# Gated delta attention on one core: level 0 of a recursive triangular inverse rewritten, with a new order of every engine's steps

**Profiler page.** How to read it: one execution, slowest core, us unless ns; L and a number is a source line. 1 busy time by engine, 2 the same in 40 slices (tenths; PEclk the granted TensorE clock), 3 DMA queues, 4 the chain that set the end, 5 groups by cost and what they waited for, 6 DMA issues and landing times. The chain is left out here.

```text
span 7310.0 us, 97337 instructions
## 1 busy us (share of the span) xinstructions
PE 6376.8 (87%) x36802; PEld 4578.2 (63%) x36802; DVE 3963.3 (54%) x6934; ACT 2695.3 (37%) x5567; POOL 2426.2 (33%) x2928
## 2 busy tenths in 40 slices
PE   5888888888888888888789999998999899999899
PEld 3666666666666666666657777753332566766665
DVE  5666666676676676676434444426651444444322
ACT  3443443444444444444224444421555212222221
POOL 3666666666566566566300000002000001111100
PEclk8888888888888888888799999996998899999999
DMA  0000000000000000000000000000000101221200
GB/s 26 4 4 1 4 4 4 4 4 1 4 4 4 4 4 4 1 4 1 14 10 12 10 12 11 8 18 6 1 1 1 47 16 66 67 71 66 78 6 6
DMA packets 33869, 112.44 MB, mean 15 GB/s; under 512 B 4224, under 2 KB 9600, under 8 KB 33408
## 3 DMA queue, kind: packets, MB, share of 16 engines
q1 hardware_dynamic: 33408, 106.21, 4.3%
HBM read 104.10 MB, written 2.10 MB: 15 GB/s over the span
## 5 line engine op out<-in xcount | busy, mean ns | idle before, releaser
L630 POOL TENSOR_TENSOR d_kq<-d_kq,d_tot 128x256 f32<-128x256 f32 x896 | 680.4, 779 | 1166.9 <-PE d_lpd L298 1156.9
L298 PE MATMUL d_lpd<-d_kq,d_kF 128*128 128x128 f32 x3584 | 550.9, 301 | 227.4 <-POOL d_tot L632 226.3
L704 DVE COPY_PREDICATED d_MA<-d_pairs,d_lpd 128x512 f32<-128x512 int32 x448 | 397.1, 886 | 468.8 <-PE d_lpd L298 466.3
L298 PEld LDWEIGHTS d_lpd<-d_kq,d_kF 128*128 128x128 f32 x3584 | 492.6, 212 | 243.0 <-POOL d_tot L632 241.6
L555 ACT ACTIVATE d_Xs<-d_xy 128x256 f32<-128x256 f32 x384 | 147.2, 383 | 1168.1 <-PE d_xy L394 1168.1
L394 PEld LDWEIGHTS d_xy<-d_Tm,d_MA 128*128 128x128 f32 x3072 | 445.1, 213 | 206.5 <-issue 193.9
L692 DVE SCALAR_TENSOR_TENSOR d_qkv<-d_raw,d_wts,d_qkv 128x512 f32<-128x512 f32 x576 | 543.9, 945 | 28.1 <-ACT d_qkv L506 14.4
L394 PE MATMUL d_xy<-d_Tm,d_MA 128*128 128x64 f32 x3072 | 440.5, 291 | 6.7 <-ACT d_TT L520 5.2
L1634 DVE TENSOR_REDUCE r_nm<-r_rows 128x2 f32<-128x1024 f32 x256 | 302.5, 1220 | 197.5 <-PE r_rows L1489 197.2
L976 POOL TENSOR_TENSOR f1rstd<-f1var,mhalf 128x4 f32<-128x4 f32 x4 | 4.0, 1009 | 1175.5 <-DVE f1var L1001 1175.5
L1497 PE MATMUL r_cols<-r_qT,r_kT 32*128 32x512 f32 x1024 | 375.6, 668 | 14.0 <-ACT r_pT L1570 12.8
(11 more groups left out here) (395 smaller groups left out, 14145.6 us busy)
## 6 DMA issues: line engine op xcount, KB each, us to landing
e_wts<-in_w3all SPq DMA_DIRECT2D x64, 897.0 KB, 4.5
d_wts<-in_headw SPq DMA_DIRECT2D x16, 583.5 KB, 3.8
c_wqo<-in_wqo SPq DMA_DIRECT2D x32, 256.0 KB, 2.6
f3ws<-in_f3w SPq DMA_DIRECT2D x17, 384.0 KB, 8.4
f2ws<-in_f2s SPq DMA_DIRECT2D x16, 256.0 KB, 6.2
f2qs<-in_f2q SPq DMA_DIRECT2D x16, 256.0 KB, 6.9
f1ws<-in_f1w SPq DMA_DIRECT2D x8, 384.0 KB, 6.5
f0ws<-in_f0w SPq DMA_DIRECT2D x6, 384.0 KB, 5.7
```

Source lines behind the costliest of these rows:

```text
L298: last = nc.tensor.matmul(out[:, :, k], kF[:, u % 2, ch_(k)], moving[:, :, k, :, 1], start=True, stop=True)
L630: nc.gpsimd.tensor_tensor(v, v, bc(t_l[:, :, 0], 2, h), ALU.mult)
L704: nc.vector.copy_predicated(into, bc(mh(pairs[:, lv], h), 1, 2), lpd[:].rearrange("p (x m h) -> p x m h", x=2, h=h)).then_inc(masked, 1)
```

**Timings so far.**

- time, median of 3 runs (range): 7296.25 us (7283.07 to 7300.23)
- profiled execution: own time / span: 7311.82 us / 7310.0 us
- busy in the whole span: PE 87%, PEld 63%, DVE 54%, ACT 37%, POOL 33%
- changed stage: first and last start of its products (L298): 119.0 and 3585.4 us, 64 units, so about 54.2 us a unit
- 2000 to 3000 us, all of it in the stage: PE 824.92, DVE 695.65, POOL 621.67, ACT 418.99 us busy; granted clock 0.88
- one unit's period, 2000 to 2054 us: PE 44.52, DVE 38.25, POOL 34.72, ACT 22.97 us busy

**Computes.**

```python
def step(S, inp):
    q_t, k_t, v_t, g_t, b_t = inp
    S = S * jnp.exp(g_t)[..., None]
    kv = jnp.einsum('bhk,bhkv->bhv', k_t, S)
    delta = (v_t - kv) * b_t[..., None]
    S = S + k_t[..., None] * delta[..., None, :]
    return (S, jnp.einsum('bhk,bhkv->bhv', q_t * scale, S))
```

**Change tried.**

- **Level 0.** Before, one `copy_predicated` masked both halves of `lpd`, VectorE formed `TT = ident - MA`, TensorE transposed `TT` at the end of the slot, and ScalarE copied the result to `Tm` in the next. Now the key half is masked alone, TensorE transposes `MA[:, 0]` itself, and VectorE writes `Tm = ident - xy` straight from PSUM; `TT` and the query half's mask come beside it. Behind the transposes TensorE runs `products(ul, 1)`, which now waits for the second mask too.
- **TensorE's order in the slot of level 0.** Before: recurrence, products 0, a projection, chunk work, transposes, products 1, with the output projection (`Y_AT`) a slot later. Now: gate projection, recurrence, `kF` transposes, products 0, output projection, chunk work, transposes, products 1, chunk work.
- **GpSimd.** Both multiplies of `kq` in `scale` are one instruction. The levels move a slot later against `ROOT_AT`, so that the power function (L643) and its followers no longer stand right ahead of `scale(ul, 0)`; the small network's steps are spread over other slots, and the residual add is four pieces.
- **VectorE and ScalarE.** The three taps of each convolution and the polynomial steps (`horner`) are laid singly between other steps, the rounding of `qkv` becomes three instructions, the first `R` of a sequence moves to ScalarE, and the order of nearly all steps is new. The broadcasts of `a1` and `rb` (L466, L471) are transposed two slots after the slot of `BETA_AT` instead of at its end. PSUM banks, `vtok` and `eq` buffers are reassigned to suit.

The core of the diff:

```diff
@@ -169,8 +169,8 @@
-MLP_AT, HID_AT, BETA_AT, Z_AT, POLY_AT, W_AT, KQ_AT, LV_AT = 9, 10, 11, 12, 13, 14, 15, 16
-GATE_AT, KH_AT, CHUNK_AT, OUT_AT, RMS_AT, Y_AT = 18, 22, 23, 27, 28, 31
+MLP_AT, MLP2_AT, HID_AT, BETA_AT, Z_AT, POLY_AT, W_AT, KQ_AT, LV_AT = 9, 10, 11, 11, 13, 14, 15, 16, 17
+GATE_AT, KH_AT, CHUNK_AT, OUT_AT, RMS_AT, Y_AT = 17, 24, 24, 28, 29, 31
...
@@ -308,57 +308,13 @@
-                    if level and lv == 0:
-                        pe.wait_ge(kq0_ready, ul + 1)
-                        pe.wait_ge(kq1_ready, ul + 1)
-                        if ul:
-                            pe.wait_ge(masked, 7 * ul)
-                        products(ul, 0)
...
                     if level and lv:
                         pe.wait_ge(masked, 7 * ul + lv + 1)
                         if lv == 1:
                             pe.wait_ge(tm0_ready, ul + 1)
+                            pe.wait_ge(tt0_ready, ul + 1)
                         else:
                             pe.wait_ge(tm_ready, 5 * ul + lv - 1)
                             pe.wait_ge(tt_ready, 5 * ul + lv - 1)
...
+                        project(u, 0, W_Q, 0)
+                    if level and lv == 0:
+                        pe.wait_ge(kq0_ready, ul + 1)
+                        pe.wait_ge(kq1_ready, ul + 1)
+                        if ul:
+                            pe.wait_ge(masked, 7 * ul)
+                        products(ul, 0)
+                    if (u := at(g, Y_AT)) is not None:
...
+                        for j in range(NC):
+                            bank = 2 if j < 2 else 3
+                            last = nc.tensor.matmul(fr[:, bank, (j % 2) * D:(j % 2 + 1) * D], og[:, ch_(j)], wo[:, head(u) % 2], start=True, stop=True)
+                        last.then_inc(yo_mm, 1)
...
+                    if level and lv == 0:
+                        pe.wait_ge(mask0_ready, ul + 1)
+                        for j in range(NC):
+                            last = nc.tensor.transpose(xy[:, ch_(j)], MA[:, 0, ch_(j)], T.ident[:])
+                        last.then_inc(tr_mm, 1)
+                        pe.wait_ge(scaled, 7 * ul + 1)
+                        pe.wait_ge(masked, 7 * ul + 1)
+                        products(ul, 1)
                     if chunk:
...
-                    if level and lv == 0:
-                        pe.wait_ge(tt0_ready, ul + 1)
-                        for j in range(NC):
-                            last = nc.tensor.transpose(xy[:, ch_(j)], TT[:, ul % 2, ch_(j)], T.ident[:])
-                        last.then_inc(tr_mm, 1)
-                        pe.wait_ge(scaled, 7 * ul + 1)
-                        products(ul, 1)
...
@@ -510,72 +490,43 @@
-                    if level and lv == 1:
-                        act.wait_ge(tr_mm, 6 * ul + 1)
-                        nc.scalar.activation(Tm[:], xy[:], ACT.Copy).then_inc(tm0_ready, 1)
...
@@ -625,58 +603,61 @@
-                    for x in range(2):
-                        v = odd(kq[:, u % 2, x], h)
-                        nc.gpsimd.tensor_tensor(v, v, bc(t_l[:, :, 0], 2, h), ALU.mult)
+                    v = kq[:, u % 2].rearrange("p x (m two h) -> p x m two h", two=2, h=h)[:, :, :, 1]
+                    nc.gpsimd.tensor_tensor(v, v, bc(bc(t_l[:, :, 0], 2, h), 1, 2), ALU.mult)
                     nc.gpsimd.tensor_tensor(f, f, bc(t_l[:, :, 1], 2, h), ALU.mult)
                     nc.gpsimd.tensor_tensor(t_n, t_l[:, :, 0], t_l[:, :, 1], ALU.mult).then_inc(scaled, 1)
...
+                    if level and lv == 0:
+                        scale(ul, 0)
...
                     if (u := at(g, ROOT_AT)) is not None:
                         pool.wait_ge(sums_ready, u + 1)
                         ch.link(nc.gpsimd.tensor_tensor(pw[:, u % 3], st[:, u % 2], bc(half[:].to_broadcast([P, 5]), 2, NC), ALU.pow))
...
+                    if level and 1 <= lv < 6:
+                        scale(ul, lv + 1)
+                    if level and lv == 0:
+                        scale(ul, 1)
...
@@ -685,22 +666,21 @@
-                def taps(u, x):
-                    dve.wait_ge(*w_loaded(u))
-                    dve.wait_ge(evac[x], u + 1)
-                    for i in range(3):
-                        step = nc.vector.scalar_tensor_tensor(qkv[:, u % 3, x], raw[:, u % 2, x, i:i + GRP], tap(u, x, i), qkv[:, u % 3, x], ALU.mult, ALU.add)
-                        if i < 2:
-                            ch.link(step)
-                    step.then_inc(conv[x], 1)
+                def convolve(u, x, i):
+                    if i == 0:
+                        dve.wait_ge(*w_loaded(u))
+                        dve.wait_ge(evac[x], u + 1)
+                    step = nc.vector.scalar_tensor_tensor(qkv[:, u % 3, x], raw[:, u % 2, x, i:i + GRP], tap(u, x, i), qkv[:, u % 3, x], ALU.mult, ALU.add)
+                    if i < 2:
+                        ch.link(step)
+                    else:
+                        step.then_inc(conv[x], 1)
...
+                    if level and lv == 0:
+                        dve.wait_ge(p_mm, 7 * ul + 1)
+                        nc.vector.copy_predicated(odd(MA[:, 0], 1), mh(pairs[:, 0], 1), mh(lpd[:, 0:256], 1)).then_inc(mask0_ready, 1)
...
+                    if lv == 0 and level:
+                        dve.wait_ge(mask0_ready, ul + 1)
+                        nc.vector.tensor_tensor(c3(TT[:, ul % 2]), bc(T.ident[:], 1, NC), c3(MA[:, 0]), ALU.subtract).then_inc(tt0_ready, 1)
...
                     if level and lv == 0:
-                        mask(ul, 0)
-                        dve.wait_ge(masked, 7 * ul + 1)
-                        nc.vector.tensor_tensor(c3(TT[:, ul % 2]), bc(T.ident[:], 1, NC), c3(MA[:, 0]), ALU.subtract).then_inc(tt0_ready, 1)
+                    if level and lv == 0:
+                        dve.wait_ge(tr_mm, 6 * ul + 1)
+                        nc.vector.tensor_tensor(c3(Tm[:]), bc(T.ident[:], 1, NC), c3(xy[:]), ALU.subtract).then_inc(tm0_ready, 1)
...
```

More of the change, by code:

```diff
@@ L323, in _ @@
[L323 to L334, removed]
@@ L371, in _ @@
                         if u:
-                            pe.wait_ge(err_sq, u)
+                            pe.wait_ge(sums_ready, u)
                         nc.tensor.matmul(fr[:, 3, :], wsv[:], qkv[:, u % 3, 1], start=True, stop=True).then_inc(vh_mm, 1)
+                    if chunk and not (first(uc) and k == 0):
+                        if k == 0:
+                            pe.wait_ge(scaled, 7 * uc + 7)
+                        pe.wait_ge(s_ready, 4 * uc + k)
+                        nc.tensor.matmul(ca[:, 0:P], kq[:, uc % 2, 0, ch_(k)], St[:, uc % 2], start=True, stop=True).then_inc(w_mm, 1)
@@ new lines, in _ @@
+                    if (u := at(g, K_AT)) is not None:
+                        pe.wait_ge(*w_loaded(u))
+                        if u:
+                            pe.wait_ge(vtok_ready, u)
+                        project(u, 1, W_K, 0)
+                    if (u := at(g, KQ_AT)) is not None:
+                        pe.wait_ge(kF_ready, u + 1)
+                        if u >= 2:
+                            pe.wait_ge(ms_ready, u - 1)
+                        for j in range(NC):
+                            last = nc.tensor.matmul(fr[:, 2, ch_(j)], kF[:, u % 2, ch_(j)], qkv[:, u % 3, 0, ch_(j)], start=True, stop=True)
+                        last.then_inc(dg_mm, 1)
@@ new lines, in _ @@
+                    if (u := at(g, Z_AT)) is not None:
+                        pe.wait_ge(scal_ready, u + 1)
+                        if u:
+                            pe.wait_ge(tg_ready, u)
+                        pe.wait_ge(evac[2], min(u + 2, NU0))
+                        for j in range(NC):
+                            nc.tensor.transpose(fr[:, 1, ch_(j)], a1[:, j:j + 1].to_broadcast([P, P]), T.ident[:])
+                        if u >= 3:
+                            pe.wait_ge(y_read, u - 2)
+                        if u:
+                            pe.wait_ge(diag_ready, u)
+                        for j in range(NC):
+                            last = nc.tensor.transpose(fr[:, 2, ch_(j)], rb[:, j:j + 1].to_broadcast([P, P]), T.ident[:])
+                        last.then_inc(bc_mm, 1)
@@ new lines, in _ @@
+                    if (u := at(g, KH_AT)) is not None:
+                        pe.wait_ge(scaled, 7 * u + 7)
+                        pe.wait_ge(sums_ready, min(u + 3, NU0))
+                        if u >= 2:
+                            pe.wait_ge(y_read, u - 1)
+                        if u:
+                            pe.wait_ge(khat_ready, u)
+                        for j in range(NC):
+                            last = nc.tensor.transpose(fr[:, 3, ch_(j)], kF[:, u % 2, ch_(j)], T.ident[:])
+                        last.then_inc(kh_mm, 1)
@@ L395, in _ @@
                         last.then_inc(x_mm, 1)
+                    if (u := at(g, Q_AT)) is not None:
+                        pe.wait_ge(evac[1], u + 1)
+                        project(u, 0, W_Q, 0)
```

(159 more changed lines are left out.)

268 lines of the change are left out of this document (102 added, 166 removed).

**Outcome.** Change in run time: -6.1%.

| | before | after |
|---|---|---|
| time, median (range) | 7294.35 us (7283.07 to 7300.23) | 6855.47 us (6832.39 to 6860.68) |
| ratio, 95% interval | | 0.9394 (0.937 to 0.9418) |
| span of the profiled execution | 7310.0 us | 6854.9 us |
| period of a unit (first to last start of `TT = ident - MA`, over 63) | 54.51 us | 47.43 us |
| of it PE busy / PE idle | 44.94 / 9.57 us | 42.70 / 4.73 us |

A forecast was written before the change was run, and what follows sets the result against it. TensorE was the fullest engine, 44.5 us busy of about 54.2 a unit. Savings of 2, 1.2 and 1.3 us less 0.7 gave 3.8 a unit, by 64 units 243 us: 7053 us predicted, range 6870 to 7270.

The forecast's parts named there:

- the second hole: TensorE's wait for the broadcast scalars, 2.1 us each before; the broadcasts' later slot was to save 1.3 us a unit.
- the clock: Matmuls behind the first hole run at granted clock 0.50; faster matmuls there were to save 1.2 us a unit.
- The hole at level 0: TensorE's 3.50 us wait for the scaling while the power function holds GpSimd; 2 us a unit to be saved.
- two holes to close: TensorE's waits for level 0's scaling and for the broadcast scalars, taken as 2 and 1.3 us a unit saved.
- new waits: Waits that the denser order makes, taken as 0.7 us a unit given back.
- the first hole: The hole at level 0: TensorE waits 3.6 us, with some 3 us more in slow matmuls behind it.
- nearly 1 us of work more a unit: VectorE's work added by the change, on an engine busy 38 of 54 us.
- The savings of single holes: 2 us from the first hole, 1.2 from the clock behind it, 1.3 from the second, summed per unit.
- The slower outcome that was weighed: Products 1 also wait for the second mask: 1.5 us a unit above savings, about 7390 us; slower had chance 0.14.

**Why the forecast had the right sign and too small a size.**

**Main cause.** The kernel takes 6855 us instead of 7294 because the joint order of steps on all engines leaves TensorE 4.73 us idle in each of 64 units instead of 9.57, and because its matmuls then run more often at full clock: 42.70 us busy instead of 44.94 for the same work, the mean granted clock 0.94 instead of 0.88 (1000 to 3000 us, as all figures per unit here). The rewrite of level 0 that gives the change its name is no part of it that can be measured: with the old masking, transposes and copy of level 0 put back alone, and the new order kept, the kernel took 6868 us, and the intervals of the two ratios to the kernel before overlap (0.9407 and 0.9394).

The forecast was 3.8 us a unit; 7.08 were measured. The 3.3 us between them are 1.4 for a third hole that the forecast left out, 0.8 for the second hole, 1.0 for the clock and 0.1 for the rest. Its steps one by one:

- *The hole at level 0, where TensorE waits for GpSimd's scaling behind the power function, gives 2 us.* Right: that wait fell from 3.5 to 1.6 us a unit.
- *The hole ahead of the broadcast scalars gives 1.3 us.* Too small: all 2.1 us went. The reason given, that the broadcasts move to a later slot, is the smaller part. With them alone put back the wait was 0.8 us and the kernel took 6903 us, 47 us more; the rest was gone because the scalars were ready sooner.
- *There are two holes to close.* There were three: the forecast put a hole of 1.4 us a unit ahead of the statistics matmuls at nothing, without a reason. This is the step that failed most plainly. The waits of the kernel before show the hole, but with "issue" in place of an engine's name (`PE d_fr L381 <- issue: 51.8, 37, 1.4`). ScalarE's timeline points to the cause: the squares of the error stood behind the softplus steps and ended at 2007.71, and TensorE's 14 matmuls began at 2007.81:

```profile
2005.56 0.63 ACT L600 ACTIVATE d_ez<-d_ez 128x512 f32<-128x512 f32 x1
...
2007.09 0.62 ACT L606 ACTIVATE d_sqs<-d_sqs 128x512 f32<-128x512 f32 x1
...
2007.81 1.92 PE L381 MATMUL d_fr<-d_sqs,d_pick 128*32 128x512 f32 x14 [1.40 <-issue]
```

  In the kernel before, with the squares moved ahead of softplus, this wait was gone.

- *0.7 us is given back to new waits.* Right: the waits other than these three grew by 0.6 us a unit in sum.
- *The clock gives back 1.2 us.* Too small: busy time fell by 2.24 us. The clock had been priced behind the first hole alone. In the kernel before, the eight broadcast transposes behind the second hole ran at half clock as well; before, then after:

```profile
2052.46 1.12 PE L466 MATMUL d_fr<-ident,d_a 128*128 128x128 f32 x4 [2.12 <-DVE d_rb L815]
```

```profile
2043.95 0.60 PE L353 MATMUL d_fr<-ident,d_a 128*128 128x128 f32 x4
```

  The Trainium skill (TensorE: Matmul & The Clock Gate, What's actually happening) describes a gate that puts the array at half its clock after idleness; the traces agree, with 0.50 granted from 2032 to 2042 us in the kernel before, behind the hole at level 0. The price does not follow the length of the hole: behind the 1.40 us ahead of the statistics matmuls the same trace shows 1.00 (2008 to 2010 us), and in the next units as well, so that the third hole cost its own length and no clock.
- *VectorE gets nearly 1 us of work more a unit.* It did not: its busy time fell from 37.9 to 36.2 us a unit. Of this, 1.4 us is one multiply that no longer runs beside a long GpSimd add (below).
- *The savings of single holes add up.* They do not. From the changed kernel, with the power function, its readers and the small network's first steps put back ahead of the scaling of level 0, the time was 7287 us; with the output projection alone moved behind products 1, 7218 us; with the error squares alone moved behind softplus, which itself runs a slot later than before, 7304 us. Each of these three moves costs 362 to 449 us, where the whole change gained 439. In the first of them only 1.5 us of the 6.9 us lost a unit is idle time; 5.4 us is work at the lower clock, 0.83 in the mean. In the other direction, the kernel before with the power function moved behind the scaling, its readers moved with it, and the error squares moved ahead of softplus took 7359 us, where the kernel before, timed beside it, took 7299: the two holes closed and larger ones opened, one of 4.5 us at level 1 and others elsewhere.

So the mechanism (holes of TensorE and the half clock behind them) was read rightly in the main, and the sum over single holes was the wrong instrument: it missed one, took another too small, and could not tell whether the new places fit each other. The slower outcome that was weighed, products 1 waiting for the second mask, did not come: in the whole changed kernel that wait shows once, with 0.7 us. That one step out of place is dear is true all the same, but of other steps, as these three moves show.

What stays open: how the gain would divide among the very many other small moves (the taps and polynomial steps laid singly, the fused multiply on GpSimd, the slots of the levels against the projections). They were not tried one by one, and the runs above say that such shares would not add. The rewrite of level 0 was not tried inside the old order either; that it has no share there is not shown.

**What to carry to other kernels.**

In a software pipeline whose engines run in program order, price an order as a whole: count TensorE's idle and busy time per period from the trace, every wait of it, also those that the profile puts down to "issue", and follow those to the last writer on the other engine's timeline. Moving one long step out of a critical place pays only if the place that it moves to has slack of its own: in the old order the same power function in front of the scaling of level 1 left a wait of 4.5 us, against 3.5 us in front of that of level 0. And judge a hole by the granted clock of the stretch behind it, not by its length alone.

**What the runs showed of the hardware.**

**The clock fell behind two waits that were shorter than one behind which it held.** In the changed kernel the clock falls around 2013 us behind two waits of 0.66 and 0.57 us, and does so at this place in the next units too (2058, 2106 and 2158 us). It holds through a wait of 1.36 us at 2030. What stood ahead of the fall were eight matmuls with a moving side of one column (L469):

```profile
2009.29 1.00 PE L469 MATMUL d_fr<-ones,d_osq 128*128 128x1 f32 x8
2010.95 0.66 PE L303 MATMUL d_xy<-ident,d_Tm 128*128 128x128 f32 x4 [0.66 <-DVE d_Tm L824]
2012.18 1.08 PE L389 MATMUL d_xy<-d_Tm,d_MA 128*128 128x64 f32 x8 [0.57 <-ACT d_TT L505]
2013.09 1.91 PE L298 MATMUL d_lpd<-d_kq,d_kF 128*128 128x128 f32 x8
```

```profile
2014.00:2016.00 2.00, 2.00 (x12) 2.00 (x11) 1.93 (x4) 0.00 (x0) 1.75 (x4) 0.50 0.00 0
...
2030.00:2032.00 2.00, 1.70 (x14) 1.66 (x14) 1.97 (x4) 1.55 (x2) 1.92 (x3) 1.00 0.00 0
```

Level 0 is not safe either: two units on, its wait is 1.46 us with one of 2.01 us behind it (1.36 and 1.09 us at 2030), and there the clock falls to 0.50 (2130 to 2132 us). Whether the one-column matmuls are the reason for the fall at 2013 us was not tried.

**A VectorE multiply held up beside GpSimd.** Before, the product of the hidden layer with its weights took 2.22 us in the median and in the mean of 1000 to 3000 us, its shortest 0.42, in the first unit, with GpSimd idle; at 2048 us it ended 0.3 us behind a GpSimd add of 2.36 us that ran beside it. After, it took 0.84 us in the median, with that add elsewhere. View by source line, before and after, and the two steps in time:

```profile
L765 DVE TENSOR_TENSOR d_hid<-d_hid,d_mlp x64: 419/2224/2232, 97.5 to 3520.8; 128x256 f32<-128x256 f32 x64
```

```profile
L716 DVE SCALAR_TENSOR_TENSOR d_hid<-d_hid,d_mlp x64: 424/836/994, 96.4 to 3078.0; 128x256 f32<-128x256 f32 x64
```

```profile
2045.70 2.36 POOL L677 TENSOR_TENSOR x_res<-x_res,d_y 128x1024 f32<-128x1024 f32 x1
...
2046.13 2.22 DVE L765 TENSOR_TENSOR d_hid<-d_hid,d_mlp 128x256 f32<-128x256 f32 x1
```

This is 1.4 us of VectorE right on the way to the broadcast scalars. The operation's form changed as well (`scalar_tensor_tensor` for `tensor_tensor`), but the form is not the reason: with the output projection moved behind products 1, where GpSimd idles during this step, the new form took 0.43 us in the mean, as little as the old one alone. The Trainium skill (SBUF — State Buffer, Who interferes with whom) states that a VectorE instruction with two SBUF inputs contends with a GpSimd instruction that reads SBUF, and that whoever issues first holds the shared ports until it is done; the traces agree: before, the multiply began behind the add (2046.13 against 2045.70 us) and ended 0.3 us behind it, and in the changed kernel it took 0.83 us beside a multiply of GpSimd (2033.11 against 2032.37 us) and ended 0.3 us behind that.
